# Split masks in one 96-row matmul, interleaved query parts, and the first three attention slots in another order

**Trace summary.** How to read it: one execution, slowest core, us unless ns; L and a number is a source line. 1 busy time by engine, 2 the same in 40 slices (tenths; PEclk the granted TensorE clock), 3 DMA queues, 4 the chain that set the end, 5 groups by cost and what they waited for, 6 DMA issues and landing times.

```text
span 220.1 us, 4746 instructions
## 1 busy us (share of the span) xinstructions
PE 178.2 (81%) x1773; PEld 135.9 (62%) x1773; DVE 139.6 (63%) x403; ACT 119.2 (54%) x206; POOL 99.2 (45%) x169
## 2 busy tenths in 40 slices
PE   0069749986899867789668889889996999979994
PEld 0046527663567526555455648778795787968893
DVE  4979595706569797787184985758466243755322
ACT  2696765453765966996684442573636635430220
POOL 7651011300687546495835323663447442650451
PEclk9999965699999996999996999999999699999999
DMA  6786999994000310000000000000100000000001
GB/s 197 218 346 147 112 113 112 111 133 142 4 3 1 132 63 0 5 3 2 5 0 0 3 5 3 1 0 4 31 24 0 3 24 6 20 0 27 25 0 48
DMA packets 6490, 11.42 MB, mean 52 GB/s; under 512 B 1700, under 2 KB 5188, under 8 KB 6085
## 3 DMA queue, kind: packets, MB, share of 16 engines
q1 hardware_dynamic: 5317, 10.08, 22.7%
q10 hardware_dynamic: 1088, 1.05, 1.4%
q0 software_dynamic: 64, 0.00, 0.1%
HBM read 6.74 MB, written 1.05 MB: 35 GB/s over the span
## 4 chain that ended last, share of the span: by engine, by line
PE 53%; DVE 20%; ACT 12%; issue 6%; POOL 4%; DMA 3%; SPq 1%; POOLq 0%; DVEq 0%; ACTq 0%
PE PS L1384 7%; PE PS L1316 5%; PE PS L1377 5%; PE PS L1302 4%; PE PS L1217 3%; DVE negm L916 3%; PE PS L1139 3%; PE PS L1080 3%; PE PS L1350 3%; DVE g_h L1008 2%; PE PS L1057 2%; PE PS L1278 2%; ACT swT_s L630 2%; ACT xn L523 2%; PE PS L1281 2%
## 5 line engine op out<-in xcount | busy, mean ns | idle before, releaser
L679 ACT ACTIVATE prob<-PS 128x384 f32<-128x384 f32 x64 | 28.1, 490 | 21.6 <-PE PS L1303 20.8
L916 DVE TENSOR_REDUCE negm<-PS 128x2 f32<-128x512 f32 (+1 forms) x48 | 31.8, 686 | 10.7 <-PE PS L1281 9.9
L506 POOL TENSOR_TENSOR g_l<-cx,g_h 128x256 fp32r<-128x256 f32 x32 | 23.5, 743 | 32.8 <-DVE g_h L1008 32.8
L392 POOL TENSOR_SCALAR_AFFINE_SELECT prob<-prob 128x256 f32<-128x256 f32 x64 | 24.9, 407 | 24.1 <-ACT prob L679 23.9
L694 ACT ACTIVATE cx<-PS 128x256 f32<-128x256 f32 x32 | 12.3, 384 | 37.2 <-PE PS L1377 26.2
L420 POOL TENSOR_TENSOR rstd<-vare,half_neg 128x2 f32<-128x2 f32 x16 | 11.1, 696 | 26.6 <-DVE vare L717 26.6
L1384 PE MATMUL PS<-W_h,g_h 128*128 128x256 f32 x64 | 20.3, 316 | 2.6 <-ACT cx L694 2.3
L1008 DVE CAST g_h<-cx 128x256 fp32r<-128x256 f32 x32 | 11.0, 350 | 14.7 <-ACT cx L694 14.4
L1278 PE MATMUL PS<-caus_b,ident_b 128*128 128x256 bf16 (+1 forms) x48 | 15.1, 314 | 4.9 <-DVE negm L916 3.8
L1384 PE MATMUL PS<-W_l,g_h 128*128 128x256 f32 x64 | 18.2, 284 | 0.0
L1384 PE MATMUL PS<-W_h,g_l 128*128 128x256 f32 x64 | 18.1, 283 | 0.0
(11 more groups left out here) (205 smaller groups left out, 486.3 us busy)
## 6 DMA issues: line engine op xcount, KB each, us to landing
kst<-prob SPq DMA_DIRECT2D x6, 512.0 KB, 17.1
swT_s<-in_swT SPq DMA_DIRECT2D x1, 2048.0 KB, 7.9
x<-in_W1T SPq DMA_DIRECT2D x1, 1024.0 KB, 13.0
x<-in_W2T SPq DMA_DIRECT2D x1, 1024.0 KB, 4.9
out<-x SPq DMA_DIRECT2D x8, 128.0 KB, 1.8
x<-in_x ACTq DMA_DIRECT2D x2, 256.0 KB, 4.4
x<-in_x SPq DMA_DIRECT2D x2, 256.0 KB, 4.0
cx<-in_ctx SPq DMA_DIRECT2D x2, 256.0 KB, 6.2
```

Of the source, the lines that this page charges most:

```text
L392: return nc.gpsimd.affine_select(out=ap, in_=ap, pattern=pattern, base=base, channel_multiplier=mul, compare_op=op, fill=fill)
L506: nc.gpsimd.tensor_tensor(g_l[:, m, :], gT[:, n % 2, :], g_h[:, m, :].bitcast(F32), ALU.subtract).then_inc(g_low, 1)
L679: nc.scalar.activation(prob[:, u % NPROB, :], PS[:, 3 + u % 2, 0:S + P], ACT.Exp, scale=ATT_SCALE).then_inc(exp_done, 1)
L916: nc.vector.tensor_reduce(to, PS[:, n % 2, :].rearrange("p (h k) -> p h k", k=keys), AX.X, ALU.max, negate=True).then_inc(max_done, 1)
```

**Timings so far.**

| what | value |
|---|---|
| time, median of 3 | 220.37 us (219.25 to 222.29) |
| time of the profiled execution | 221.88 us |
| its span | 220.1 us |
| busy: TensorE, VectorE, ScalarE, GpSimd | 178.2, 139.6, 119.2, 99.2 us |
| share of the chain that ended last: TensorE, VectorE, ScalarE | 53%, 20%, 12% |
| granted clock of TensorE, 30 to 40 us | 0.50 |
| first exponential of slot 1 | 94.36 us |
| 94.3 to 116.7 us (slot 1): TensorE, VectorE, ScalarE, GpSimd busy | 18.07, 15.20, 17.42, 15.40 us |
| 116.7 to 141.0 us (slot 2): the same | 21.74, 17.62, 9.21, 9.36 us |

**Reference program.**

```python
def ln(x): ...                       # without scale and bias
# 1. cross product, both factors rounded to FP8 with one scale each
x = x + tanh(g_xattn[0]) * (fp8(ln(x)) @ fp8(ctx) + mask)
# 2. expert feed-forward: 2 of 8 experts for a batch, then w3
x = x + tanh(g_ffn[0]) * (experts(ln(x)) @ w3.T + b3)
# 3. causal attention, 16 heads of 16; keys and values are ctx
q, k, v = heads(ln(x)), heads(ctx), heads(ctx)
x = x + tanh(g_xattn[1]) * softmax(causal(q @ k.T / 4)) @ v
# 4. feed-forward of 16 blocks of 64, each token uses 4
h = gelu(ln(x) @ W1.T) * chosen_blocks(ln(x) @ Wr.T + br)
x = x + tanh(g_ffn[1]) * (h @ W2.T)
```

**Change tried.** The mask and its scale are laid out with three split parts at partitions 0, 32 and 64 of 96, so that one matmul of 96 rows takes the place of three of one row; the rest is zero. The six parts of a query stand interleaved (the part is the innermost index, so the rows of a part are every sixth partition), and the keys are written to every sixth partition likewise. In the cross-attention part, ScalarE issues the scaled copies of batches 2 and 3 earlier, and the masks of batches 2 and 3 come before the transposes of batch 3. The fill of `vaug` goes from GpSimd to VectorE, two W1 pieces come later. The maxima of batch 0 are transposed and sent in slot 0 and no longer wait for the queries of batch 1; the heads of batch 0 begin at step 3 of slot 1, not 7. Two heads of batch 1 are computed at the end of slot 1. Transposes and copies of the queries of batch 3, and the split of W2 (in four pieces), go to slot 2. Some idle turns of TensorE are dropped, moved or added.

```diff
@@ -45,6 +45,8 @@
 
 ROW_STEPS = (range(12), [*range(12), *range(13, 17)], [*range(3, 11), *range(17, 23)], range(3, 9))
 LAG = 7
+FIRST_LAG = 3
+AHEAD = 2
 NPROB = 8
...
-                mask_row = before_units.enter_context(nc.sbuf_tensor("mask_row", [1, B, D], F32))[:]
-                mask_h, mask_l = (before_units.enter_context(nc.sbuf_tensor(n, [1, B, D], F32R))[:] for n in ("mask_h", "mask_l"))
-                mask_scale = before_units.enter_context(nc.sbuf_tensor("mask_scale", [1, P], F32))[:]
-                scale_h, scale_l = (before_units.enter_context(nc.sbuf_tensor(n, [1, P], F32R))[:] for n in ("scale_h", "scale_l"))
+                mask_row = before_units.enter_context(nc.sbuf_tensor("mask_row", [KQ, B, D], F32))[:]
+                mask_parts = before_units.enter_context(nc.sbuf_tensor("mask_parts", [KQ, B, D], F32R))[:]
+                used_row = before_units.enter_context(nc.sbuf_tensor("used_row", [KQ, 1], F32))[:]
...
@@ -148,7 +151,8 @@
         b2x = sbuf("b2x", [P, B])
 
         qparts = sbuf("qparts", [P, 2 * TB * H * KQ], BF16)
-        qpart = qparts[:].rearrange("p (a t h k d) -> p a t h k d", a=2, t=TB, h=H, k=6)
+        qrows = qparts[:].rearrange("p (a t h r) -> p a t h r", a=2, t=TB, h=H)
+        qpart = qparts[:].rearrange("p (a t h d k) -> p a t h k d", a=2, t=TB, h=H, d=HD)
...
@@ -291,7 +296,7 @@
             return slice(32 * n, 32 * (n + 1))
 
         def max_bank(b):
-            return (5, 6, 5, 0)[b]
+            return (4, 6, 5, 0)[b]
 
         def result_bank(t):
 
@@ -308,7 +313,8 @@
             return i - 3 if s == 2 else i
 
 
-        TRANSPOSES2, COPIES2 = (4, 5, 10, 12), (5, 6, 11, 13)
+        TRANSPOSES2, COPIES2 = (4, 5, 9, 11), (5, 6, 10, 12)
+        TRANSPOSES3, COPIES3 = (6, 8, 10, 12), (7, 9, 11, 13)
 
         def row_unit(s, i):
 
@@ -321,9 +327,13 @@
             if n is not None and n % 12 == 11:
                 return n // 12
 
+        def transposed_later(s):
+
+            return 2 if s == 1 else 3
+
         def output_step(s, i):
 
-            return i - LAG if s == 1 else i
+            return i - FIRST_LAG if s == 1 else i + AHEAD if s == 2 else i
...
-            sp.dma_start(mask_row, mask.rearrange("b o d -> o b d")).then_inc(in_mask, 16)
+            sp.wait_ge(mask_zero, 1)
+            for n in range(3):
+                sp.dma_start(mask_row[32 * n:32 * n + 1], mask.rearrange("b o d -> o b d")).then_inc(in_mask, 16)
             sp.dma_start(swT_s[:], swT).then_inc(in_sw, 16)
             for a, v in ((w1_s[:, 0:HD], w1r), (w1_s[:, HD:HD + 1], b1r), (w2_s[:, 0:HD], w2r), (w2_s[:, HD:HD + 1], b2r)):
                 sp.dma_start(a, v).then_inc(in_w12, 16)
@@ -348,7 +360,7 @@
             for part, groups in enumerate(((0, 3, 5), (1, 4), (2,))):
                 sp.wait_ge((kh_done, km_done, kl_done)[part], 2)
                 for k in groups:
-                    sp.dma_start(kst[HD * k:HD * (k + 1), :, :], kpart[:, part, :, :]).then_inc(key_in, 16)
+                    sp.dma_start(kst[k:KQ:6, :, :], kpart[:, part, :, :]).then_inc(key_in, 16)
             sp.wait_ge(x1_done, B)
             sp.dma_start(raw_w, W1T.rearrange("p c n -> p (c n)")).then_inc(in_W1, 16)
...
                 inverse_std(0, b)
-
-            pool.wait_ge(in_mask, 16)
-            link(nc.gpsimd.tensor_copy(mask_h, mask_row))
-            nc.gpsimd.tensor_tensor(mask_l, mask_row, mask_h.bitcast(F32), ALU.subtract).then_inc(mask_split, 1)
+                if b == 0:
+                    nc.gpsimd.memset(mask_row, 0.0).then_inc(mask_zero, 1)
+
+            pool.wait_ge(in_mask, 48)
+            link(nc.gpsimd.tensor_copy(mask_parts, mask_row))
+            nc.gpsimd.tensor_tensor(mask_parts[32:33], mask_row[32:33], mask_parts[32:33].bitcast(F32), ALU.subtract).then_inc(mask_split, 1)
+            pool.wait_ge(mask_split, 1)
             pool.wait_ge(in_b3, 16)
             pool.wait_ge(tanh_done, 1)
             link(nc.gpsimd.tensor_scalar(b3_s[:], b3_s[:], tg[:, 2:3], 0.0, ALU.mult, ALU.add))
...
@@ -458,7 +473,6 @@
                 pool.wait_ge(qm_done, halves(b))
                 nc.gpsimd.tensor_tensor(v[:, :, 5, :], heads(tiles(xn, b)), v[:, :, 3, :], ALU.subtract).then_inc(qpart_done, 1)
 
-            W1_rest(0)
             inverse_std(2, 0)
             for t in range(TB):
                 pool.wait_ge(qh_done, t + 1)
...
@@ -467,35 +481,41 @@
             for t in range(TB):
                 pool.wait_ge(qm_done, t + 1)
                 nc.gpsimd.tensor_tensor(first_parts(t)[:, :, 5, :], first_rest(t), first_parts(t)[:, :, 3, :], ALU.subtract).then_inc(qpart_done, 1)
+            inverse_std(2, 2)
+            W1_rest(0)
+            inverse_std(2, 3)
             W1_rest(1)
-            inverse_std(2, 2)
             query_rest(1)
-            inverse_std(2, 3)
             query_low(1)
-            pool.wait_ge(xatt_ps, B)
-            nc.gpsimd.memset(vaug[:, :, :, HD:2 * HD].rearrange("p t h d -> p (t h) d"), 1.0).then_inc(vones_done, 1)
             query_rest(2)
...
-            nc.gpsimd.tensor_tensor(W2_l[:].rearrange("p m n -> p (m n)"), raw_w,
-                                    W2_h[:].rearrange("p m n -> p (m n)").bitcast(F32), ALU.subtract).then_inc(W2_low, 1)
+            def causal(u):
+                pool.wait_ge(exp_done, u + 1)
+                diagonal = prob[:, u % NPROB, :].rearrange("p (a q) -> p a q", q=P)[:, 0:3:2, :]
+                where(diagonal, [[0, TB], [1, P]], 0, -1, ALU.is_ge, 0.0).then_inc(prob_done, 1)
+
+            def W2_rest(n):
+                m = slice(2 * n, 2 * (n + 1))
+                pool.wait_ge(in_W2, 16)
+                pool.wait_ge(W2_high, 1)
+                nc.gpsimd.tensor_tensor(W2_l[:, m, :].rearrange("p m n -> p (m n)"), raw_w[:, 2 * D * n:2 * D * (n + 1)],
+                                        W2_h[:, m, :].rearrange("p m n -> p (m n)").bitcast(F32), ALU.subtract).then_inc(W2_low, 1)
 
             for s in range(SLOTS):
                 for i in range(STEPS):
-                    if s == 1 and i == 10:
-                        query_rest(3)
+                    if s == 2 and i in (8, 11, 14, 17):
+                        W2_rest((i - 8) // 3)
+                    if s == 2 and i == 4:
+                        query_low(3)
                     if 1 <= s <= B and 0 <= output_step(s, i) < H:
-                        u = H * (s - 1) + output_step(s, i)
-
-                        pool.wait_ge(exp_done, u + 1)
-                        diagonal = prob[:, u % NPROB, :].rearrange("p (a q) -> p a q", q=P)[:, 0:3:2, :]
-                        where(diagonal, [[0, TB], [1, P]], 0, -1, ALU.is_ge, 0.0).then_inc(prob_done, 1)
+                        causal(H * (s - 1) + output_step(s, i))
                 if s == 1:
-                    query_low(3)
+                    query_rest(3)
+                    for n in range(AHEAD):
...
+                    inverse_std(3, 0)
                     block_rows()
-                    inverse_std(3, 0)
                 if 2 <= s <= B + 1:
 
                     for m in range(M1):
@@ -565,12 +585,12 @@
             two_casts(0)
             key_cast(0, 1)
             two_casts(1)
+            two_casts(2)
             qxT_copy(0)
             key_cast(1, 0)
-            two_casts(2)
+            two_casts(3)
             qxT_copy(1)
             key_cast(1, 1)
-            two_casts(3)
             key_cast(2, 0)
             qxT_copy(2)
...
@@ -633,11 +653,11 @@
             act.wait_ge(b1_done, 1)
             for i in range(4):
                 expert_gelu(i)
-            act.wait_ge(in_W1, 16)
-            nc.scalar.copy(W1_h[:].rearrange("p c n -> p (c n)"), raw_w).then_inc(W1_high, 1)
             for i in range(4, B * K0):
                 expert_gelu(i)
             load_table(ACT.Exp)
+            act.wait_ge(in_W1, 16)
+            nc.scalar.copy(W1_h[:].rearrange("p c n -> p (c n)"), raw_w).then_inc(W1_high, 1)
             act.wait_ge(ones_in, 16)
             act.wait_ge(rstd_done[2], 1)
...
@@ -657,34 +677,38 @@
             query_high(2)
             query_copy(1, 0)
             query_copy(1, 1)
-            query_norm(3)
-            query_middle(2)
             query_copy(1, 2)
             query_copy(1, 3)
-            act.wait_ge(in_W2, 16)
-            act.wait_ge(down_ps, B)
-            nc.scalar.copy(W2_h[:].rearrange("p m n -> p (m n)"), raw_w).then_inc(W2_high, 1)
+            query_norm(3)
+
+            def attention_exp(u):
+                act.wait_ge(score_ps, u + 1)
+                if u >= NPROB:
+                    act.wait_ge(pv_ps, (u - NPROB) // 4 + 1)
+                nc.scalar.activation(prob[:, u % NPROB, :], PS[:, 3 + u % 2, 0:S + P], ACT.Exp, scale=ATT_SCALE).then_inc(exp_done, 1)
 
             for s in range(SLOTS):
                 for i in range(STEPS):
-                    if s == 1 and i == 9:
+                    if s == 1 and i == 19:
                         query_high(3)
```

(108 more changed lines are left out.)

**Effect.** Run time went up by 4.5%.

The kernel after takes 230.6 us (229.08 to 231.55, 4 runs) against 220.5 us (219.25 to 222.29): 1.0446 times as long, with a 95% interval of 1.0349 to 1.0542. The profiled execution took 229.08 us, its span is 226.8 us. That is 4.5% slower, where 212 us was forecast. ScalarE is busy for 135.1 us (119.2 before), VectorE for 147.0 (139.6), TensorE for 176.0 (178.2).

The account below looks back on a forecast made before the run. It took the kernel as bound by a chain hopping between partly idle engines, where the wait ending last counts: 220.4 - 3.5 - 1 - 5 + 2 - 3 + 1.5 = 211.4, given as 212 us, range 206.5 to 217.0.

Parts of the forecast that it names:

- The cross-attention part: Cross-attention start: one 96-row mask matmul a batch ahead of the transposes, and earlier scaled copies, save 3.5 of 4.6 us.
- The two waits: Cross-attention start: VectorE's 2.56 us for ScalarE's scaled copies, and batch 2's residual's 2.06 us for the product behind mask matmuls.
- Fewer idle turns and an earlier normalisation: Before slot 0: three removed idle turns of TensorE and an earlier normalisation give about 1 us.
- Heads would start 5 us earlier: Slots 0 and 1: GpSimd's fill moves away and maxima transposes no longer wait for batch 2's query copies; about 5 us.
- Sharing steps with row maxima: Slots 0 and 1: earlier heads share steps with more row maxima, which takes back 2 us.
- the tail of slot 1: Batch 3's query cast, subtraction and copies leave the chain between 106.0 and 110.9 us, saving about 3 us.
- Slot 2 would take 1.5 us more: TensorE, busy 21.7 of slot 2's 24.3 us, gets 32 more transposes less two heads: about 1.5 us added.
- The way to the other side: Strongest way to end not faster: interleaved parts slow casts, slot 1's heads crawl, slot 2 grows 6 us: 220 us.

**Why the prediction was wrong.**

The forecast was 212 us and faster; the kernel takes 230.6. It followed waits that the change takes away, and priced the work it moves at its old durations and as if its new place were free: nothing in its sum stands for slower casts or for GpSimd.

- **Main cause.** The change makes casts slow by its layout (ScalarE's cast of a query into three parts takes 5.34 us, 1.48 before) and puts GpSimd's work in slot 2's way, and the two stand side by side. With the casts of two and three parts walked by address and GpSimd's block rows and W2 split moved, the kernel takes 221.7 us and not 230.6. One alone gives 228.8 or 226.5 us. Part of what the two waits cost together is TensorE's clock: between 112 and 142 us it was granted at the lower level (1.2 GHz) for 13.7 us after the change, for 6.8 and 17.1 us with one of the edits, and not at all with both. The remaining changes, good and bad, come out at about nothing against 220.5 us.
- **The cross-attention part would give 3.5 us.** At the end of the routing it had given 5.2. The two waits were read rightly, but not what the gain hung on. With this part alone on the kernel before, TensorE stopped for 6.70 us in the middle of the routing while key transfers filled the DMA engines, and the kernel took 225.9 us. It is the key rows on every sixth partition, landing in 10.0 us in place of 17.1, that let the gain through; the forecast gave them nothing, so that the front came out well was luck. The section "Door 1: The DMA port swizzle" of the Trainium skill's page "SBUF — State Buffer" says that a transfer's bandwidth depends on how many of 16 ports its partitions reach; 16 neighbours against 16 spread over 96 fits that, and so do these landings.
- **Fewer idle turns and an earlier normalisation would give 1 us.** The change drops five idle turns there, not three, and the stretch from the routing to the first row maximum took 2.0 us more. For 0.8 us of that the scores of the first maximum were there (70.51 us) and VectorE was not: its operation on two values took 2.24 us (0.49 before) and ended at 71.41 us, as GpSimd's subtraction for W1 did (71.39), which the change had moved there. The other 1.2 us are in the casts, subtractions and copies ahead of the scores; ScalarE's one-part casts among them grew from 0.41 to 1.06 us. Its two-part casts are not the cause: shortened from 3.85 to 2.14 us for the two, they moved the first maximum by 0.1 us. The idle turns put back changed nothing while the slow casts stood (230.4 us).
- **Heads would start 5 us earlier.** The maxima did go out sooner: from the split to the first exponential 6.8 us in place of 11.0. But before the split 3.7 us were lost. The maxima of batch 0 wait in VectorE's order for its query cast, and this for ScalarE's cast of 5.34 us; with that cast at 1.9 us 1.3 of the 3.7 came back. The rest stood behind the same wait: VectorE's own casts into the new layout took 1.0 to 1.2 us each (0.42 before), and with TensorE's clock at its lower level from 72 to 86 us row maxima came every 0.84 us and not 0.68.
- **Sharing steps with row maxima would take back 2, and the tail of slot 1 give 3.** From the first exponential to the statistics it took 2.1 us more, not 1 less. With the parts of a query back in runs of 16 values that stretch was 21.2 us too, against 19.2 before, so this is the order itself. A likely reason, which no run isolates: before, the wait for the maxima's transfer was filled with row maxima of batch 1; with earlier heads the same maxima come behind. Then the normalisation waited 2.2 us more for the two-part cast of 3.59 us; with this cast at 1.9 us it waited 0.3 us more.
- **Slot 2 would take 1.5 us more.** From the normalisation to the first gelu it took 6.5 us more. With GpSimd's two pieces moved it was 2.1 us more (20.4 against 18.3 us), near the 1.5 forecast from TensorE's work alone: what was missed is GpSimd, 3.2 us of block rows ahead of two masks, and a weight split during which VectorE's operations of 0.17 and 0.35 us took 1.05 and 1.37, as they ended only with GpSimd's.
- **The way to the other side** had been named rightly in kind, slow casts and a slot 2 longer by 6 us, but priced at 220 us, and a time slower by over 2% had a chance of 0.04. The slow casts were not priced from any row: nothing in the trace before had a write six values apart, and the factor was 3.6. What lengthened slot 2 was GpSimd, not a TensorE that was nearly full.

What stays open: whether a late fetch of instructions is why TensorE stopped in the routing. No wait of the program stands there. The Trainium skill, "Runtime: NRT & Kernel Launch", section "Instruction fetch mechanics", says that an engine's sequencer fetches its instructions in blocks through a DMA queue of its own. The DMA records of the traces fit that. One instruction queue moves 14 packets of 16 KB in each of these runs. With the cross-attention part alone such a packet moved from 47.76 to 49.59 us, and TensorE went on at 50.91; with the layout undone it was 47.70 to 49.54, and 51.07. In the kernel before a shorter stop of 0.61 us, at nearly the same place, ended at 48.97 us, 1.5 us behind a packet that ended at 47.47, while the keys still came in until 50.57. So the stops end 1.3 to 1.5 us behind this packet, not with the keys. In the kernel after the packet moved from 40.81 to 41.76 us, and nothing stopped. The traces don't name the engine of the queue, and no run changed a fetch by itself. Nor was it tried which of GpSimd's two pieces gave more.

**What to carry to other kernels.**

Price a moved operation in its new place and its new layout: what runs beside it and on which engine, what its engine issues next, and whether successive writes are still neighbours. A layout that helps a transfer can slow every write into it; walk the writes by address where the values allow it. When an edit that shortens a busy engine by 13 us gives 2, look for a second engine whose work ends at the same time and undo both.

**What the runs showed of the hardware.**

- A cast of 128x1536 values to bf16 took ScalarE 1.48 us with runs of 16 neighbours, 5.34 us with steps of 12 bytes, and 1.92 us into the same places when triples of neighbours were written in a row. VectorE's cast of 512 values went from 0.42 to 1.02 us, GpSimd's subtraction of 512 values into the same layout from 1.15 to 1.92. The Trainium skill, "Advanced Engine Details and Errata", section "SBUF Cachelines", says that full speed needs at least two accesses in a row to a line of 16 bytes; steps of 12 bytes mostly miss that and triples meet it, and the runs agree.
- Six key transfers of 512 KB each landed in a median of 17.1 to 18.7 us on 16 neighbouring partitions and of 8.6 to 10.0 us on every sixth.
- While DMA engines were full, TensorE stopped for 6.2 to 6.7 us with nothing to wait for in the program; it went on 1.3 to 1.5 us after a 16 KB packet of an instruction queue, and the granted clock was at its lower level for 10.2 and 17.1 us, from within the stop on. A shorter compute chain ran into this and made the kernel slower.
- VectorE's operations on a few values in SBUF lasted until the GpSimd operation beside them was over: 2.24 us on two values beside a subtraction of 2.35 us, 1.05 us in place of 0.17 beside one of 1.27. In the kernels before and after, every such long operation ended 0.02 to 0.08 us after GpSimd's. With the subtraction moved the cast was back at 0.17; row maxima read from PSUM kept their 0.69 us throughout.
